# Projection stage of a four-layer graph kernel: begun inside the third stage, turned without a copy, stores and loads regrouped

## What was changed

The first x3 rows are turned and multiplied by the k weights on TensorE during the third stage's last chunk; the spread matrix and the first two adjacency rows of the fourth stage are fetched once the turning of the last chunk but one is over, and ScalarE casts the spread matrix before that chunk's end. The rows are turned straight from xb, without x3c. The k product comes first in a round and has another bank, and VectorE takes the k remainder before the value sum. x3 is stored chunk by chunk in the third stage; the skip rows of a round go in one store instead of two, before the q store, and both before the next mask rows; the q loads for the first chunk are spread over rounds 1 to 4 instead of following each other in round 1.

```diff
@@ -204,15 +204,16 @@
                  [xb[:, i * N // 2:(i + 1) * N // 2].bitcast(BF16) for i in range(HT)]]
         rows3 = [sb(f"rows3_{k}", [P, QW], F32, l3) for k in range(2)]
         qs = [sb(f"qs{h}", [P, HW], F32R, l3) for h in range(HEADS)]
+        early = ExitStack()
+        x3t = [sb(f"x3t{b}", [D, CW], F32, early) for b in range(2)]
+        spread_f = sb("spread_f", [P, HEADS, 2, P], F32, early)
+        spread = sb("spread", [P, HEADS, 2, P], F32R, early)
+        early.close()
         score = [sb(f"score{b}", [P, N], F32, l3) for b in range(2)]
         prep = ExitStack()
-        x3t = [sb(f"x3t{b}", [D, CW], F32, prep) for b in range(2)]
         skip_out = [sb(f"skip_out{b}", [P, CW], F32, prep) for b in range(2)]
         q_out = [sb(f"q_out{b}", [P, 2, CW], F32R, prep) for b in range(2)]
-        x3c = [sb(f"x3c{b}", [P, CW], F32, prep) for b in range(2)]
         k_out = [sb(f"k_out{b}", [P, 2, CW], F32R, prep) for b in range(2)]
-        spread_f = sb("spread_f", [P, HEADS, 2, P], F32, prep)
-        spread = sb("spread", [P, HEADS, 2, P], F32R, prep)
         prep.close()
         probt = sb("probt", [P, NT, HW], F32, l3)
         rest_in = sb("rest_in", [P, 2, HW], F32, l3)
@@ -405,7 +405,7 @@
             eng.wait_ge(pp_mm, PPM * NC)
             for b in range(2):
                 eng.wait_ge(q_saved[b], 16 * NC // 2)
-                eng.wait_ge(skip_saved[b], 16 * 2 * NC // 2)
+                eng.wait_ge(skip_saved[b], 16 * NC // 2)
 
         def one(ap):
             return ap.rearrange("o p n -> (o p) n")
@@ -468,6 +468,10 @@
                 src = one(a_rows[bass.ds(HT * jj + i, 1), :, :])
                 sp.dma_start(rows2[i][:, :], src).then_inc(rows2_in[i], 16)
 
+            def save_x3(jj):
+                sp.wait_ge(x3_done, jj + 1)
+                sp.dma_start(rest_dram[1, jj, :, :], xb[:, HW * jj:HW * jj + HW]).then_inc(x3_saved, 16)
+
             def body2(jj, b):
                 for u in range(UNITS):
                     if u == 0 and inside(jj, HC) and not (isinstance(jj, int) and jj == 0):
@@ -481,6 +485,8 @@
                         wait(sp, mix_done, 2 * (n - 3))
                         src = a_cols[bass.ds(jj - 1, 1), :, 4 * u:4 * u + 4, :].rearrange("o p m n -> (o p) m n")
                         sp.dma_start(cols2[u % 4][:, :, :], src).then_inc(cols2_in[u % 4], 16)
+                    if u == 6 and inside(jj - 3, HC):
+                        save_x3(jj - 3)
 
 
             for i in range(HT):
@@ -495,7 +501,6 @@
                 body2(jj, 0)
 
 
-            sp.wait_ge(turn2, 2 * UNITS * HC)
             def load_q(jj, h):
 
                 src = q_dram[:, C * h:C * h + C, bass.ds(HW * jj, HW)]
@@ -512,30 +517,29 @@
                 src = rest_dram[:, bass.ds(jj, 1), :, :].rearrange("w o p n -> (o p) w n")
                 sp.dma_start(rest_in[:, :, :], src).then_inc(rest_loaded, 16)
 
+            sp.wait_ge(turn2, 2 * UNITS * (HC - 1))
+            sp.dma_start(spread_f[:, :, :, :], a["spread"]).then_inc(spread_in, 16)
             for n in range(2):
                 load_rows3(0, n)
-            sp.wait_ge(x3_done, HC)
-            sp.dma_start(spread_f[:, :, :, :], a["spread"]).then_inc(spread_in, 16)
-            sp.dma_start(rest_dram[1, :, :, :].rearrange("c p n -> p c n"),
-                         xb[:, :].rearrange("p (c n) -> p c n", n=HW)).then_inc(x3_saved, 16)
+            for jj in range(HC - 2, HC):
+                save_x3(jj)
 
             for j in range(NC):
                 b = j % 2
+                sp.wait_ge(pp_dve, PPD * j + 3)
+                sp.dma_start(rest_dram[0, 2 * j:2 * j + 2, :, :].rearrange("c p n -> p c n"),
+                             skip_out[b][:, :].rearrange("p (c n) -> p c n", c=2)).then_inc(skip_saved[b], 16)
+                sp.wait_ge(pp_dve, PPD * j + 4)
+                sp.dma_start(q_dram[:, :, CW * j:CW * j + CW].rearrange("w p n -> p w n"),
+                             q_out[b][:, :, :].bitcast(F32)).then_inc(q_saved[b], 16)
                 if j + 2 < HT * NQ:
                     sp.wait_ge(mask_done, j + 1)
                     load_rows3(0, j + 2)
-                sp.wait_ge(pp_dve, PPD * j + 4)
-                for c in range(2):
-                    dst = one(rest_dram[0, 2 * j + c:2 * j + c + 1, :, :])
-                    sp.dma_start(dst, skip_out[b][:, c * HW:(c + 1) * HW]).then_inc(skip_saved[b], 16)
-                sp.dma_start(q_dram[:, :, CW * j:CW * j + CW].rearrange("w p n -> p w n"),
-                             q_out[b][:, :, :].bitcast(F32)).then_inc(q_saved[b], 16)
-                if j == 1:
+                if 1 <= j <= HEADS:
                     sp.wait_ge(q_saved[0], 16)
-                    for h in range(HEADS):
-                        load_q(0, h)
+                    load_q(0, j - 1)
             projections_over(sp)
-            sp.wait_ge(x3_saved, 16)
+            sp.wait_ge(x3_saved, 16 * HC)
             load_rest(0)
 
             def step3(jj):
@@ -708,6 +712,11 @@
                         turn(r + 1, 1, v, 1, parity)
                     if before:
                         mix_product(r - 1, (v - 1) % UNITS, 1, (parity + (v == 0)) % 2)
+                    if (jj, u) == (HC + 1, 2):
+                        pe.wait_ge(fin2, FIN2 * (HC - 1))
+                        turn_x3(0)
+                    if (jj, u) == (HC + 1, 4):
+                        project_k(0)
                     if u == 5 and inside(jj - 2, HC):
                         pe.wait_ge(agg2_out, jj - 1)
                         for i2 in range(HT):
@@ -716,50 +725,55 @@
 
             pe.wait_ge(lo_done, NC)
             pe.wait_ge(hi_done, NC)
-            lagged(pe, HC, 2, body2)
-
-
-            pe.wait_ge(fin2, FIN2 * (HC - 1))
-            def project(j, b):
-                c = 1 - b
+            def turn_x3(j):
+                pe.wait_ge(x3_done, HC // NC * (j + 1))
+                wait(pe, x3t_done, j)
+                for i in range(CT):
+                    mm = pe.transpose(sums[:, i * P:(i + 1) * P], xb[:, CW * j + i * P:CW * j + (i + 1) * P], ident[:, :])
+                mm.then_inc(x3_turn, 1)
+
+            def project_k(j):
+                pe.wait_ge(x3t_done, j + 1)
+                if j > 0:
+                    pe.wait_ge(pp_dve, PPD * (j - 1) + 1)
+                pe.matmul(turned[1][:, :], wk[:, :], x3t[j % 2][:, :], start=True, stop=True).then_inc(pp_mm, 1)
+
+            def project(j):
+                c = j % 2
 
                 def rows(o, w, taken):
-                    wait(pe, pp_dve, PPD * (j - 2) + taken)
+                    wait(pe, pp_dve, PPD * (j - 1) + taken)
                     for i in range(CT):
                         mm = pe.matmul(o[:, i * P:(i + 1) * P], x3t[c][:, i * P:(i + 1) * P], w[:, :],
                                        start=True, stop=True)
                     mm.then_inc(pp_mm, 1)
 
-                if inside(j - 1, NC):
-                    pe.wait_ge(x3t_done, j)
-                    rows(turned[0], wv, 4)
-                    if isinstance(j, int) and j == 1:
-                        pe.wait_ge(fin2, FIN2 * HC)
-                    wait(pe, pp_dve, PPD * (j - 2) + 2)
-                    pe.matmul(turned[2][:, :], wk[:, :], x3t[c][:, :], start=True, stop=True).then_inc(pp_mm, 1)
-                    rows(turned[1], ws, 3)
-                if inside(j, NC):
-                    pe.wait_ge(x3c_done, j + 1)
-                    wait(pe, x3t_done, j)
-                    for i in range(CT):
-                        mm = pe.transpose(sums[:, i * P:(i + 1) * P], x3c[b][:, i * P:(i + 1) * P], ident[:, :])
-                    mm.then_inc(x3_turn, 1)
-                if inside(j - 1, NC):
-                    pe.wait_ge(pp_dve, PPD * (j - 1) + 1)
-                    pe.matmul(turned[0][:, :], wq[:, :], x3t[c][:, :], start=True, stop=True).then_inc(pp_mm, 1)
-                    if isinstance(j, int) and j == 1:
-                        pe.wait_ge(spread_done, 1)
-                    pe.wait_ge(pp_dve, PPD * (j - 1) + 2)
-                    for h in range(HEADS):
-                        if h < 2:
-                            wait(pe, pp_act, PPA * (j - 2) + 3 + h)
-                        else:
-                            wait(pe, pp_dve, PPD * (j - 2) + 3 + h)
-                        for w in range(2):
-                            mm = pe.matmul(banks[h], spread[:, h, w, :], k_out[c][:, w, :], start=(w == 0), stop=(w == 1))
-                        mm.then_inc(pp_mm, 1)
-
-            lagged(pe, NC, 1, project)
+                rows(turned[0], wv, 4)
+                if j == 0:
+                    pe.wait_ge(fin2, FIN2 * HC)
+                rows(turned[2], ws, 3)
+                if j + 1 < NC:
+                    turn_x3(j + 1)
+                pe.wait_ge(pp_dve, PPD * j + 2)
+                pe.matmul(turned[0][:, :], wq[:, :], x3t[c][:, :], start=True, stop=True).then_inc(pp_mm, 1)
+                if j == 0:
```

(88 more changed lines are left out.)

## The computation

```python
x = _layernorm(x + _L2_gnn_ref(...))          # third layer: its result is called x3 here
# fourth layer
q = (x @ Wq + bq).reshape(n, H, C)            # H = 4 heads, C = 32
k = (x @ Wk + bk).reshape(n, H, C)
v = (x @ Wv + bv).reshape(n, H, C)
attn = jnp.einsum('nhc,mhc->hnm', q, k) / np.float32(np.sqrt(C))
neg = jnp.where((adj == 0.0)[None], -jnp.inf, attn)
alpha = ...                                    # softmax over the edges
out = jnp.einsum('hnm,mhc->hnc', alpha, v)     # then put back as n x (C*H)
x_r = x @ Ws + bs
beta = jax.nn.sigmoid(jnp.concatenate([out, x_r, out - x_r], axis=-1) @ Wb)
x = _layernorm(x + beta * x_r + (1.0 - beta) * out)
```

## Baseline

| what | value |
|---|---|
| time, median of 3 | 2047.5 us |
| profiled execution, its own time / its span | 2049.21 us / 2047.4 us |
| TensorE busy | 1992.8 us, 97% of the span |
| VectorE / ScalarE busy | 1750.1 us, 85% / 1338.0 us, 65% |
| projection stage, 977 to 1037 us: TensorE busy from 977 to 987, 987 to 996, 996 to 1016.7, 1016.7 to 1037 | 5.42 of 10.0, 8.93 of 9.0, 18.18 of 20.7, 19.18 of 20.3 us |
| granted TensorE clock in these four stretches | 1.00, 0.81, 1.00, 0.92 of full speed |
| one value or skip sum, one k or q remainder on VectorE | 0.69, 0.74 us |
| one k or q part, one copy to x3c, to x3t on ScalarE | 0.69, 0.62, 0.59 us |
| first turn of x3 on TensorE (4 instructions) | 0.63 us |

### Its profile

One profiled execution on the slowest core, in us unless ns is written; L12 is line 12 of the kernel. 1 busy time (PEld: TensorE's weight loads), 2 busy tenths in 40 slices (PEclk: granted clock), 3 DMA queues, 4 the chain that ended last, 5 costly groups with the idle time before them and its releaser, 6 DMA issues.

```text
span 2047.4 us, 37451 instructions
## 1 busy us (share of the span) xinstructions
PE 1992.8 (97%) x14080; PEld 1515.3 (74%) x14080; DVE 1750.1 (85%) x3583; ACT 1338.0 (65%) x1651; POOL 697.7 (34%) x384
## 2 busy tenths in 40 slices
PE   8999989989999999999899999999999999999997
PEld 3444578867888888888667777777777777777775
DVE  5998889977888888887588999999999999999896
ACT  0000168755445444453479999999999999999996
POOL 1331242320000000000463555565555464645421
PEclk9999999999999999999999999999999999999999
DMA  9888889957777777774642322332322322322300
GB/s 365 316 302 295 304 314 346 362 212 281 261 276 265 257 257 255 278 263 150 215 146 66 97 75 72 98 98 64 101 68 78 99 88 74 92 78 79 98 13 6
DMA packets 104624, 366.69 MB, mean 179 GB/s; under 512 B 9088, under 2 KB 31104, under 8 KB 100352
## 3 DMA queue, kind: packets, MB, share of 16 engines
q1 hardware_dynamic: 103680, 362.20, 50.9%
q0 software_dynamic: 768, 2.10, 0.3%
HBM read 353.78 MB, written 10.49 MB: 178 GB/s over the span
## 4 chain that ended last, share of the span: by engine, by line
PE 86%; DVE 7%; POOL 3%; ACT 2%; DMA 1%; issue 1%; SPq 1%; ACTq 0%; DVEq 0%; POOLq 0%
PE turned L789 23%; PE pair L772 13%; PE sums L806 12%; PE pair L607 10%; PE turned L670 5%; PE turned L679 5%; PE sums L679 5%; DVE low L1246 3%; PE pair L574 3%; PE pair L572 3%; PE pair L573 3%; PE sums L815 1%; POOL rstd L1081 1%; POOL var_e L1079 1%; PE pair L600 1%
## 5 line engine op out<-in xcount | busy, mean ns | idle before, releaser
L789 PE MATMUL turned<-ident,score 128*128 128x128 f32 x4096 | 525.8, 275 | 0.5 <-ACT probt L1023 0.4
L1014 ACT ACTIVATE score<-score,negmax 128x2048 f32<-128x2048 f32 x256 | 512.7, 2005 | 16.0 <-DVE negmax L1486 7.3
L789 PEld LDWEIGHTS turned<-ident,score 128*128 128x128 f32 x4096 | 464.9, 142 | 73.5 <-issue 36.1
L1023 ACT COPY probt<-turned 128x512 f32<-128x512 f32 x704 | 372.2, 593 | 75.6 <-PE turned L789 71.2
L1473 DVE CUSTOM_DVE_ANT_0 score<-pair,mask 128x1024 f32<-128x1024 f32 x256 | 306.9, 1219 | 30.2 <-PE pair L772 29.0
L1473 DVE CUSTOM_DVE_ANT_0 score<-pair,xb 128x1024 f32<-128x1024 f32 x256 | 307.0, 1218 | 29.4 <-PE pair L772 29.4
L772 PE MATMUL pair<-keys,qs 128*128 128x512 f32 x1024 | 327.5, 428 | 3.2 <-DVE qmax L1473 2.2
L1079 POOL TENSOR_SCALAR var_e<-mv 128x2 f32<-128x2 f32 (+1 forms) x48 | 40.2, 837 | 809.9 <-DVE mv L1415 460.8
L1136 POOL TENSOR_SCALAR mask<-rows 128x1024 bf16<-128x1024 f32 x64 | 232.5, 3633 | 94.5 <-DMA rows<-in_adj_rows 91.2
L1136 POOL TENSOR_SCALAR xb<-rows 128x1024 bf16<-128x1024 f32 x64 | 232.5, 3633 | 77.5 <-DMA rows<-in_adj_rows 74.0
L1370 DVE SCALAR_TENSOR_TENSOR mix<-cols,dis,turned 128x256 f32<-128x256 f32 x512 | 222.2, 476 | 37.6 <-PE turned L670 35.8
(11 more groups left out here) (139 smaller groups left out, 2743.0 us busy)
## 6 DMA issues: line engine op xcount, KB each, us to landing
raw<-in_adj_cols SPq DMA_DIRECT2D x128, 1024.0 KB, 5.0
rows<-in_adj_rows SPq DMA_DIRECT2D x32, 2048.0 KB, 7.7
cols<-in_adj_cols SPq DMA_DIRECT2D x128, 512.0 KB, 4.8
rows<-in_adj_rows SPq DMA_DIRECT2D x128, 512.0 KB, 4.4
qs<-q_dram SPq DMA_DIRECT2D x128, 64.0 KB
q_dram<-q_out SPq DMA_DIRECT2D x8, 512.0 KB, 3.5
rest_in<-rest_dram SPq DMA_DIRECT2D x16, 256.0 KB, 5.8
xa<-in_x SPq DMA_DIRECT2D x4, 512.0 KB, 10.8
```

The source lines that it names most:

```text
L789: mm = pe.transpose(turned[slot][:, m * P:(m + 1) * P], score[s % 2][:, t * P:(t + 1) * P], ident[:, :])
L1014: act.activation(score[s % 2][:, m], score[s % 2][:, m], ACT.Exp, bias=negmax3[:, s % 2:s % 2 + 1], accum_out=den3[:, h, half_, i:i + 1]). ...
L1023: act.copy(probt[:, 4 * q:4 * q + 4, i * P:(i + 1) * P], turned[bank_no[STEPS * jj + s, q] % 3][:, :].rearrange("p (m n) -> p m n", m=4))\
```

## Measured

Change in run time: -0.22%.

Over 20 executions of each kernel, the changed one takes 2043.89 us (median; 2042.77 to 2048.46) and the one before 2048.82 us (2046.68 to 2051.38). The ratio is 0.9978, with a 95% interval of 0.9971 to 0.9985: faster by 0.22%, which is 4.5 us of 2048.82 (3.1 to 5.9); the two medians themselves differ by 4.9 us. Of the forecast 7.0 us about two thirds came; the forecast time, 2040.5 us, was 3.4 us too low, and the range of 2037.0 to 2044.0 just held the median of 2043.89.

What follows compares the result with a forecast made beforehand. TensorE was taken to set the pace where the change acts. Head 2.0, middle round 3.5 and last three rounds 1.5 us summed to 7.0 us saved; forecast 2040.5 us, range 2037.0 to 2044.0.

Steps and rivals of the forecast that it cites:

- The gap in the middle: Fourth stage's start: one round takes 9.38 instead of 5.90 us, its q store queued behind eight q loads; 3.5 us to gain.
- the slow products after the idle time: Last three rounds, 1017.55 to 1036.74: 19.2 instead of 17.7 us, with slower products after idle time; 1.5 us to gain.
- The store order: Rounds at the fourth stage's start: stores go ahead of the mask rows; no size of its own given.
- The head: After the last x3 rows (981.86): early spread matrix lets spread products start about 985.1 instead of 987.07; gain near 2.0 us.
- The delay by the early turn and k product: End of stage three: the early turn and k product delay the head's chain by an estimated 0.8 us.
- VectorE's order: Each round: k before the values may make the q product wait 0.1 to 0.2 us, about 1 us at worst.

## Review

### Why the prediction was right in direction and too large

**The main cause.** The kernel is faster because the eight q loads of the first chunk no longer follow each other in one round. With that alone done in the old kernel, the stretch from the third stage's last softmax scaling pass to the last spread product fell from 87.40 to 82.32 us, 5.08 of the 6.0 us that the whole change took out of it (81.40), and the kernel ran at a ratio of 0.9976 (0.9966 to 0.9986), as the full change did (0.9978, 0.9971 to 0.9985).

**The gap in the middle: right, and its reason sharper than said.** The prediction gave 3.5 us to a round that waited for a q store queued behind the loads, and 1.5 us to the slow products after the idle time. Together 5.0; the loads alone, spread, gave back 5.08, of which 0.1 came at the head. What made eight loads of 64 KB so heavy is their shape. Their outermost dimension is 2, and while they ran the DMA engines were 0.12 to 0.13 busy, two of sixteen, at 36 to 47 GB/s. Cut in the old kernel into 16 loads with 32 rows outermost, they kept the queue as long (7.82 us against 7.90), and the store behind them was issued only 1.2 us earlier in the stretch; but it landed in time, and the stretch fell to 82.07 us. The rival, that the queue's time to issue the loads holds up the store, is excluded by that but for those 1.2 us.

The Trainium skill, "DMA: Bandwidth & Descriptors", section "Why a DMA increments its semaphore by 16 and not by 1", says that a transfer is split over as many engines, up to 16, as divide the slowest dimension of both of its access patterns. The trace agrees: 0.12 to 0.13 of the engines were busy with 2 outermost, and 0.27 to 0.37, more than two of sixteen can give, with 32.

**The store order: no gain of its own to be seen.** The prediction named the stores' new place ahead of the mask rows without giving it a price. With the loads spread in the old kernel, no compute engine waited for a store, so nothing was left for the order to save. With the row of loads put back into the changed kernel, the stretch grew by 1.96 us and not by 5, though ScalarE waited nearly as long for the held store, 3.35 us instead of 3.83. TensorE stood idle for 1.67 instead of 3.37 us, as the k product, now first in a round and with its own bank, ran meanwhile, and no slow products followed. No run parts this from what the stores' new place may have saved there.

**The head: right in kind, 0.35 us too large.** The early spread matrix was to start the first spread products sooner, for 2.0 us in all. Their end moved from 40.80 to 39.15 us into the stretch: 1.65. The delay by the early turn and k product, put at 0.8, was 0.6 (the last x3 rows came 33.1 us into the stretch in all four kernels with this part, and 32.5 in all three without). What was missed is the clock: the q product took 1.57 us and not about 1.0, with the granted clock at 0.79 and 0.64 in the 6 us around it. With the matrix late again in the changed kernel the stretch was 84.60 us, 3.2 longer, and the first spread products ended at 41.9, later than in the old kernel, so the early matrix carries the whole gain of the head.

**The step that failed: VectorE's order was named and left out of the sum.** The prediction said that taking the k remainder before the value sum may hold the q product by 0.1 to 0.2 us a round, "about 1 us at worst", and then summed to 7.0 without it. Every round has the wait: 6.03 us against 5.90 in the old kernel. From the end of the first spread products to that of the last, the spread loads alone brought 46.60 us down to 41.64, and the whole change only to 42.25. So the gain in the stretch adds up to 4.96 in the rounds by the spread loads and 1.65 at the head, less 0.61 for longer rounds: 6.0 us instead of the forecast 7.0.

Against the old order the new one costs far more. With the value sum put first again in the changed kernel, the stretch is 77.11 us, 4.3 less. Of that 2.0 are in the rounds, where one takes 5.78 us; this is twice the prediction's worst case. They were partly hidden, as the rest of the change, which the prediction put at nothing in the rounds, had made them 1.4 us shorter in all (41.64 to 40.23); no run shows which part did. The other 2.3 are at the head, where the prediction had the order in its chain but never asked what it costs: the q product comes sooner, TensorE stands idle for 1.70 instead of 2.35 us, and the clock stays at 1.00, so that eight spread products take 1.83 instead of 3.01 us (one execution). The change thus gave back by this order nearly as much as the spread loads won, and that the sum came within 1.0 us of the measured stretch is in part luck: a cost and a gain that it left out stood against each other.

**What stays open.** The traces show 6.0 us in the stretch, the ratio of the runs 4.5 (3.1 to 5.9) for the whole kernel. So of the 2.5 us that the forecast was too large, 1.0 is accounted for above and 1.5 is open. Behind the stretch nothing was lost: from its end to the end of the program the two profiled executions took 1010.7 and 1010.5 us. Ahead of it, executions differ before the change does anything: the stretch began between 949.34 and 951.62 us in seven profiled executions, the changed kernel's being the latest of them. The averages are 950.24 us in the three kernels built on the old one and 950.46 in the four built on the new, so this explains 0.2 of the 1.5 us. The rest may be scatter, as the stretch of each kernel comes from one execution; no run shows that.

### What to carry to other kernels

A small load can block a large store: look at the busy share of the DMA engines while it runs, and if it is as low as the 0.12 to 0.13 seen here, change its outermost dimension or space the loads out before touching anything else. Either one alone took 5.1 to 5.3 us out of the stretch. When a reordering puts one operand of TensorE behind another engine's second piece of work, count that wait into the sum once for every round, and look at the idle time at the head of the stage: here 0.65 us more of the same wait went with the next products running at the half clock instead of the full one.

### What was not expected

The order of two VectorE instructions of 0.7 us each was worth 4.3 us, 2.0 in the rounds and 2.3 at the head. Of these 2.3 us 1.6 go with the granted clock, which fell (0.79 and 0.64) after 2.35 us of idle time and did not fall (1.00) after 1.70 us in the one execution seen. And two kernels whose queue issued its row of loads for the same 7.8 to 7.9 us, and the next store within 1.2 us of the same point of the stretch, differed by 5.3 us in the stretch.
